# The order of TensorE's first transposes and blank products, and a loop over the types on the general path

### What does this kernel compute?

```python
e_struct = einsum('bid,bjd,rd->bijr', x, x, a_rel)
e_time   = einsum('bijt,rt->bijr', cos(adj[..., None] * time_w), t_rel)
e        = leaky_relu(e_struct + e_time, negative_slope=0.2)
sel      = take_along_axis(e, clip(adj - 1, 0, 4)[..., None], axis=-1)[..., 0]
alpha    = softmax(where((adj >= 1) & (adj <= 5), sel, -9e15), axis=-1)
out      = layernorm(x + einsum('bij,bjd->bid', alpha, x))
```

### What was edited?

On TensorE the transposes of batch 0's x come ahead of the transpose of a, one blank product stands between a and the transposes of batch 1's x, and two stand behind those, where one stood. In the general path VectorE loops over the five types in a hardware loop, reading the type number from a new row of floats, instead of having five copies of the body; one buffer holds the scaled x. GpSimd writes the type numbers with one more iota.

```diff
@@ gpsimd
             nc.gpsimd.iota(type_int[:], pattern=[[0, 1]], base=1, channel_multiplier=1).then_inc(type_ready, 1)
+            nc.gpsimd.iota(type_row_int[:], pattern=[[1, R]], base=1, channel_multiplier=0).then_inc(type_row_ready, 1)
@@ tensor
             last.then_inc(warm, 1)
             pe.wait_ge(ident_ready, 1)
+            first_transpose_x()
             pe.wait_ge(a_in, 16)
             nc.tensor.transpose(o_ps[:, 0, 0:R], a_rows[:], ident[0:R, 0:R]).then_inc(a_done, 1)
-            first_transpose_x()
+            nc.tensor.matmul(pT_ps[1][:, 0, :], blank[:], blank[:], start=True, stop=True).then_inc(warm, 1)
             transpose_x(1)
-            nc.tensor.matmul(pT_ps[1][:, 0, :], blank[:], blank[:], start=True, stop=True).then_inc(warm, 1)
+            for n in range(2):
+                last = nc.tensor.matmul(pT_ps[1][:, 0, :], blank[:], blank[:], start=True, stop=True)
+            last.then_inc(warm, 1)
             pe.wait_ge(c_step, 3)
             nc.tensor.transpose(o_ps[:, 1, 0:R], c_wide[:], ident[0:R, 0:R]).then_inc(c_done, 1)
             score(0, 0)
@@ tensor, general path
-                            nc.tensor.matmul(g_bank(t), whole[0][:, 0, t * P:(t + 1) * P], whole[r % 2][:, 1, :],
+                            nc.tensor.matmul(g_bank(t), whole[0][:, 0, t * P:(t + 1) * P], whole[1][:, 1, :],
@@ vector, general path
             with dve.If(off > 0):
+                dve.wait_ge(type_row_ready, 1)
+                nc.vector.tensor_copy(type_row[:], type_row_int[:]).then_inc(g_types, 1)
+                dve.wait_ge(g_types, 1)
                 with dve.Fori(0, B, 1) as b:
...
-                    for r in range(R):
-                        if r >= 2:
-                            dve.wait_ge(g_score_done, R * NT * b + NT * (r - 1))
-                        nc.vector.tensor_scalar(whole[r % 2][:, 1, :], whole[0][:, 0, :], a_cols[:, r:r + 1], None,
+                    with dve.Fori(0, R, 1) as r:
+                        nc.vector.tensor_scalar(whole[1][:, 1, :], whole[0][:, 0, :], a_cols[:, bass.ds(r, 1)], None,
                                                 ALU.mult).then_inc(g_xa_ready, 1)
                         for t in range(NT):
-                            u = NT * r + t
-                            nc.vector.tensor_scalar(hit[u % 2][:], adj_sb[0][:, t, :], float(r + 1), None,
+                            nc.vector.tensor_scalar(hit[t % 2][:], adj_sb[0][:, t, :], type_row[:, bass.ds(r, 1)], None,
                                                     ALU.is_equal).then_inc(g_hit, 1)
...
```

More of the change, by code:

```diff
@@ L114, in gnn_resnorm_kernel @@
         neg_mean = [sb(f"neg_mean{k}", [P, NT], f32) for k in range(2)]
+        type_row_int = sb("type_row_int", [P, R], i32)
+        type_row = sb("type_row", [P, R], f32)
         off_a = sb("off_a", [P, B * NT], f32)
@@ L178, in gnn_resnorm_kernel @@
         type_ready = sem("type_ready")
+        type_row_ready = sem("type_row_ready")
         lift_ready = sem("lift_ready")
@@ L215, in gnn_resnorm_kernel @@
         passed = sem("passed")
+        g_types = sem("g_types")
         g_in = sem("g_in")
@@ L943, in _ @@
                     dve.wait_ge(g_in, 32 * b + 32)
-                    dve.wait_ge(g_fill, b + 1)
-                    for r in range(R):
-                        if r >= 2:
-                            dve.wait_ge(g_score_done, R * NT * b + NT * (r - 1))
-                        nc.vector.tensor_scalar(whole[r % 2][:, 1, :], whole[0][:, 0, :], a_cols[:, r:r + 1], None,
+                    plain_wait(dve, g_fill, b + 1)
+                    with dve.Fori(0, R, 1) as r:
+                        nc.vector.tensor_scalar(whole[1][:, 1, :], whole[0][:, 0, :], a_cols[:, bass.ds(r, 1)], None,
                                                 ALU.mult).then_inc(g_xa_ready, 1)
                         for t in range(NT):
-                            u = NT * r + t
-                            nc.vector.tensor_scalar(hit[u % 2][:], adj_sb[0][:, t, :], float(r + 1), None,
+                            nc.vector.tensor_scalar(hit[t % 2][:], adj_sb[0][:, t, :], type_row[:, bass.ds(r, 1)], None,
                                                     ALU.is_equal).then_inc(g_hit, 1)
-                            dve.wait_ge(g_e_ready, R * NT * b + u + 1)
-                            nc.vector.scalar_tensor_tensor(leaky_k[u % 2][:], e_k[u % 2][:], SLOPE, e_k[u % 2][:],
+                            dve.wait_ge(g_e_ready, R * NT * b + NT * r + t + 1)
+                            nc.vector.scalar_tensor_tensor(leaky_k[t % 2][:], e_k[t % 2][:], SLOPE, e_k[t % 2][:],
                                                            ALU.mult, ALU.max).then_inc(g_hit, 1)
-                            plain_wait(dve, g_hit, 2 * (R * NT * b + u) + 2)
-                            nc.vector.copy_predicated(e_sb[0][:, t, :], hit[u % 2][:], leaky_k[u % 2][:]).then_inc(g_picked, 1)
+                            plain_wait(dve, g_hit, 2 * R * NT * b + 2 * NT * r + 2 * t + 2)
+                            nc.vector.copy_predicated(e_sb[0][:, t, :], hit[t % 2][:], leaky_k[t % 2][:]).then_inc(g_picked, 1)
                     for t in range(NT):
```

### Where does the old version spend its time?

The page is one execution under the profiler, slowest core; times in us unless marked ns, Lnnn a source line. Parts: engine busy times, 40 slices in busy tenths (PEclk is TensorE's granted clock), DMA queues, the critical chain, the costliest instruction groups (busy, mean ns, idle before and its releaser), DMA issues.

```text
span 159.2 us, 2897 instructions
## 1 busy us (share of the span) xinstructions
PE 150.4 (95%) x734; PEld 105.3 (66%) x734; DVE 138.2 (87%) x459; ACT 139.7 (88%) x296; POOL 82.2 (52%) x129
## 2 busy tenths in 40 slices
PE   7999999999999999999999999999999999999910
PEld 6745568584957677585858677685948576665910
DVE  5749869989898989989898989899898989899960
ACT  4569999999999999999999999999999999997540
POOL 2100030376583738385674737493755837388260
PEclk9999999999999999999999999999999999999985
DMA  5999966083654647482845636382920201102213
GB/s 135 312 351 362 363 224 237 2 297 98 221 175 132 218 122 261 84 308 72 260 140 167 216 136 214 91 304 69 312 80 0 71 1 31 37 4 66 66 54 88
DMA packets 25457, 25.39 MB, mean 159 GB/s; under 512 B 857, under 2 KB 17246, under 8 KB 25438
## 3 DMA queue, kind: packets, MB, share of 16 engines
q1 hardware_dynamic: 25408, 25.17, 49.1%
q10 hardware_dynamic: 30, 0.01, 0.0%
HBM read 20.98 MB, written 4.19 MB: 158 GB/s over the span
## 4 chain that ended last, share of the span: by engine, by line
PE 88%; DVE 4%; DMA 2%; POOL 1%; ACT 1%; issue 1%; ACTq 0%; DVEq 0%
PE oT_ps L444 32%; PE pT_ps L436 16%; PE ring L427 8%; PE ring L429 8%; PE ring L428 8%; PE ring L423 5%; PE xT_ps L405 4%; PE o_ps L453 4%; DMA a_rows<-in_L_gnn_a_rel_dram 2%; DVE y_sb L820 1%; DVE y_sb L793 1%; POOL y_sb L370 1%; DVE stats L825 0%; DVE stats L800 0%; POOL rstd L354 0%
## 5 line engine op out<-in xcount | busy, mean ns | idle before, releaser
L762 DVE SCALAR_TENSOR_TENSOR lift_sb<-adj_sb,lift_sb 128x512 f32<-128x512 int32 x64 | 46.3, 724 | 10.8 <-ACT lift_sb L569 10.8
L444 PE MATMUL oT_ps<-pT_sb,x_sb 128*128 128x512 f32 x120 | 54.0, 593 | 0.0
L569 ACT ACTIVATE lift_sb<-ring,c_lift 128x512 f32<-128x512 f32 x63 | 44.1, 700 | 4.6 <-PE ring L423 2.4
L577 ACT ACTIVATE p_sb<-e_sb,low_all 128x512 f32<-128x512 f32 x64 | 46.6, 735 | 0.9 <-DVE low_all L770 0.9
L770 DVE CUSTOM_DVE_ANT_0 e_sb<-ring,lift_sb 128x512 f32<-128x512 f32 x63 | 43.2, 686 | 1.6
L436 PEld LDWEIGHTS pT_ps<-ident,p_sb 128*128 128x128 f32 x256 | 30.3, 141 | 11.9 <-ACT p_sb L577 5.1
L444 PEld LDWEIGHTS oT_ps<-pT_sb,x_sb 128*128 128x128 f32 x120 | 22.6, 189 | 23.4 <-issue 21.6
L585 ACT COPY pT_sb<-pT_ps 128x512 f32<-128x512 f32 x64 | 35.9, 590 | 1.2 <-PE pT_ps L436 1.2
L333 POOL TENSOR_SCALAR halves<-halves,a_sign 128x1024 fp32r<-128x1024 f32 x14 | 21.0, 1497 | 30.7 <-DVE halves L778 30.7
L436 PE MATMUL pT_ps<-ident,p_sb 128*128 128x128 f32 x256 | 36.2, 273 | 0.0
L348 POOL TENSOR_SCALAR y_sb<-y_sb,neg_mean,rstd 128x128 f32<-128x128 f32 x56 | 30.3, 554 | 1.5
(11 more groups left out here) (100 smaller groups left out, 135.2 us busy)
## 6 DMA issues: line engine op xcount, KB each, us to landing
adj_sb<-in_adj_dram SPq DMA_DIRECT2D x15, 1024.0 KB, 5.5
x_sb<-in_x_dram SPq DMA_DIRECT2D x16, 256.0 KB, 5.8
out_dram<-y_sb SPq DMA_DIRECT2D x15, 256.0 KB, 2.3
adj_sb<-in_adj_dram SPq DMA_DIRECT2D x4, 256.0 KB, 5.3
out_dram<-y_sb SPq DMA_DIRECT2D x2, 128.0 KB, 2.1
w_rows<-in_L_gnn_time_w_dram ACTq DMA_DIRECT2D x1, 1.2 KB
a_rows<-in_L_gnn_a_rel_dram ACTq DMA_DIRECT2D x1, 2.5 KB
t_rows<-in_L_gnn_t_rel_dram ACTq DMA_DIRECT2D x1, 1.2 KB
```

The costliest lines, as they stand in the source:

```text
L444: last = nc.tensor.matmul(oT_ps[:], x_sb[b % XBUF][:, c, :], pT_sb[b % 2][:, c, :, :], start=(c == 0), stop=(c == NT - 1))
L569: nc.scalar.activation(lift_sb[at % RING][:], score_bank(b, t), ACT.Relu, bias=c_lift[:], scale=LIFT).then_inc(lift_ready, 1)
L577: nc.scalar.activation(p_sb[k][:, t, :, :].rearrange("p c q -> p (c q)"), e_sb[k][:, t, :], ACT.Exp, bias=low_all[:, at:at + 1], scale=-1. ...
L762: nc.vector.scalar_tensor_tensor(lifted, adj_sb[b % ADJBUF][:, t, :], -1.0, lifted, ALU.add, ALU.add).then_inc(adj_added, 1)
```

### What were the times without the change?

| what | before |
|---|---|
| median of 3 runs | 159.38 us (158.93 to 159.99) |
| the profiled execution | 160.97 us, its span 159.2 us |
| PE busy | 150.4 us, 95% |
| DVE, ACT busy | 138.2 us (87%), 139.7 us (88%) |
| chain that ended last | PE 88%, DVE 4%, DMA 2%, POOL 1%, ACT 1%, issue 1% |

### What did the forecast say?

TensorE, busy 95% of the span, was taken to bound the kernel. A ramp cost of 0.75 us against an earlier clock rise left 0.6 to 0.7 us net gain, the general path nothing: 158.8 us, range 158.0 to 160.3.

### Faster or slower?

Faster: a run takes 0.86% less time than it did.

| what | before | after |
|---|---|---|
| median | 159.5 us of 7 runs (158.93 to 159.99) | 158.21 us of 7 runs (157.7 to 158.51) |
| ratio, 95% interval | | 0.9914 (0.9887 to 0.994) |
| the profiled execution, its span | 160.97 us, 159.2 us | 158.07 us, 156.3 us |
| PE busy | 150.4 us | 148.6 us |

What follows compares the result with a forecast made beforehand.

Steps and rivals of the forecast that it cites:

- an earlier rise of TensorE's clock: On the ramp: clock rises about when scores start, second score product ends near 9.4 us instead of 10.35; 0.6 to 0.7 us net.
- nothing from the general path: General path not taken: its shorter code and one 128x5 iota on GpSimd, idle until 4.94 us, were put at nothing.
- The cost of turning a later: On the ramp: a done near 5.3 us instead of 4.39, first score product near 7.65 instead of 6.91, costing 0.75 us.
- the added blank products: On TensorE's ramp: three blank products where one stood, at 0.43 us each, 0.86 us more.
- the prediction's net gain from the order: On TensorE's ramp: earlier clock rise against the later first score product, 0.6 to 0.7 us kept as net gain.
- The rival of the prediction: On the ramp: clock rises no earlier, only the 0.75 us cost is left, time 160.1 us; chance four in ten.

### Why the time came out in the range and the reason did not

The prediction said 158.8 us, a gain of 0.6 to 0.7 us from an earlier rise of TensorE's clock, and nothing from the general path. The median was 158.21 us against 159.5 before. The number lay in the range by luck: the gain that was forecast for TensorE's order did not come, and a gain of more than twice its size came from the part that was put at nothing.

**The main cause of the measured gain is the shorter code on VectorE, which is never run.** With the loop over the types alone and TensorE's order as before, the kernel took 157.77 us against 159.38, ratio 0.9894 (0.9865 to 0.9923). With the same loop and 74 memsets in the skipped branch, which make VectorE's program nearly as long again as before, it took 159.51 us, ratio 0.9991. At the end every engine reads a flag and branches over its general path. In the profile before VectorE branches at 155.9 us and arrives at the end of the block at 158.9; the other engines are there by 157.0. In the profile after it arrives 0.3 us behind its branch, and the store on SyncE ends the kernel at 156.1. So VectorE kept the kernel before open for 1.9 us beyond SyncE, and the loop alone gained 1.6. With 25 memsets, the stretch stayed at 0.3 us and the time at 157.53 us; with 74 it was 3.0 us.

What VectorE does in these 3 us is argued and not shown. A fetch of the code behind the branch would fit. The Trainium skill, page "Runtime: NRT & Kernel Launch", section "Instruction fetch mechanics", says: "A taken branch whose target isn't in the current 2-page window forces a DMA fetch of the target page before execution can continue". By that rule a longer body costs nothing until the branch's target leaves what is loaded, and then a whole fetch; the step between 25 and 74 memsets agrees. No packet of the trace bears it out: within 1.4 us of VectorE's branch the two instruction queues start three packets and one in both profiles, and in the one before none of them starts in the last 1.6 us before VectorE arrives. Nor was it tried whether the length of the skipped body decides or the place at which it ends.

**The step that failed is the shorter code of the general path, which the prediction put at nothing.** It was worth 1.6 us. The prediction reasoned that a path not taken costs nothing. But the branch that skips it is on every engine's way to the end, and the profile before showed some 4.5 us between the last row of work (GpSimd's, to 154.7 us) and the end of the span. The rows of the chain and of busy time do not reach into that stretch, and the prediction rests on no row of it.

**The rise of the clock was credited to the change; it was one execution against another.** The prediction expected an earlier rise to be worth 0.6 to 0.7 us net. It took the chain of waits of the profiled execution before, where four score passes are given 3.73 us, 0.93 each, as what the kernel does. (They started 0.85 us apart. The 8.55 and 10.35 us that it had for the ends of the first two products are 0.3 to 0.4 us early too: that chain has the second end at 10.64, and ScalarE began to read the first at 9.01.) That execution took 160.97 us, 1.6 us over the median of 159.38 in the table of the kernel before. With TensorE's order of before and only VectorE's loop changed, the profiled execution had six score passes in 2.84 us instead of 4.74, and its first weighing at 17.35 us instead of 18.58. Of eight profiles, all but the one before have the passes at 0.43 us, whichever the order. The Trainium skill, page "TensorE: Matmul & The Clock Gate", section "Part 1: The HAM clock gate (the "warmup" mystery)", has the point of the rise differ from run to run of one kernel; the two executions of one TensorE order here agree. How often it comes late in either order stays open: only one execution per kernel was traced, and of 34 timed executions of the kernel before 30 took 158.73 to 159.74 us and four 160.32 to 161.04. With the new order alone eight of 12 took 159.39 to 160.04 us and four 160.53 to 160.67, so it did not make the longer ones rarer. That these are the executions with a late clock fits the profiled one and was not shown.

**The cost of turning a later was named, and mis-sized.** The prediction had VectorE's copy of x, which before ends at 6.48 us (it called it a scaled copy, but the row is the first plain one), end near 7.4 us and the first product start at 7.65, 0.75 us later than before. Measured, the copy ended at 6.74 and the product started at 6.89. TensorE was at its high clock from the second batch's transposes on, which took 0.60 us instead of 1.06, so the added blank products cost little. With TensorE's order alone changed, the first product started at 6.74 us, against 6.56 with the loop alone and the old order, and the kernel took 159.87 us against 159.38, ratio 1.0036 (1.0005 to 1.0067). By the medians the order costs 0.5 us; the interval takes in 0.1 to 1.1. Only some 0.2 us of that are seen at the first product, and the rest stays open. The sign of the prediction's net gain from the order was wrong.

**The rival of the prediction, no earlier rise and 160.1 us, was nearer the truth for the order** (159.87 us alone), though not by its reason: the clock rose early in that run too. It missed in the whole because the shorter code was left out. Multiplied, the two halves alone give 0.9894 x 1.0036 = 0.993; the whole change measured 0.9914 (0.9887 to 0.994), so nothing is left over that the runs can see.

**Blank products did not bring anything.** With one more blank product ahead of the wait for a, the kernel took 159.81 us, ratio 1.0027; with x ahead of a and no added blank product, 160.04 us, ratio 1.0029. Both had the early clock in their profile.

### What carries over to other kernels?

Set the profiled execution's own time beside the median before you read its ramp: where it lies 1% above, a stretch that looks like a cost of the kernel can be one execution's clock. Read also what is behind the last busy row, engine by engine, down to its arrival at the closing barrier; busy time and the chain end ahead of it. A path that is never taken still has a length, and an engine that branches over it at the very end can pay some 3 us for it. So look for the engine that arrives late behind its own branch and make its path a loop; where none is late, there is nothing to gain (25 memsets more cost nothing here, 74 cost 1.6 us).

### What did the runs show of the hardware that was not expected?

- VectorE's taken branch over the unrolled path, or over the loop with 74 memsets behind it, took 2.6 to 3.1 us to the next instruction in five profiles; over the loop alone or with 25 memsets it took 0.2 to 0.3 us in three.
- The instruction queues start the same packets within 1.4 us of that branch in the late profile before as in the early one after: three on q14 and one on q8.
- ScalarE, TensorE and GpSimd, which branch over general paths of their own, arrive within 0.2 to 0.5 us of their branch in the profile before; only VectorE was late.
- The profile's PEclk digit stands at 9 in the first slices both where score passes came 0.85 us apart and where they came 0.43 us apart. The level has to be read from the spacing of equal products there.
